# A dense mask as a penalty on ScalarE and TensorE, and the sum of 16 gathered rows on VectorE

## What was changed

In the dense part the rank is now spread one tick ahead; ScalarE makes a penalty of it, `relu(16384 * (16.5 - rank))` in bf16, zero for what is kept; TensorE adds it to the score through the identity matrix, with the score's sign turned, so that `exp(-x)` is zero where masked. VectorE's mask is gone. For gathered heads VectorE goes on folding, 16 rows to 8, 4, 2 and then, in two additions, into the key row and the value row; TensorE's sum and ScalarE's two copies are gone, and a slot is free when VectorE has done the last addition. The three folds of a head run in three successive periods, the last additions at the end of the third.

```diff
-E_SLOTS = 3
+E_SLOTS = 2
+R_SLOTS = 2
+FAR = 16384.0
# GpSimd, before a gather into a used slot
-                            pool.wait_ge(small_use.filled, small_use.after(("kv", *GATHERS[i - SLOTS])))
+                            pool.wait_ge(folded, i - SLOTS + 1)
# ScalarE
-                    nc.scalar.activation(e_ring[:, k % E_SLOTS, :], s_bank[:, 0:CH], ACT.Exp).then_inc(e_ready, 1)
+                    nc.scalar.activation(e_ring[:, k % E_SLOTS, :], s_bank[:, 0:CH], ACT.Exp, scale=-1.0
+                                         ).then_inc(e_ready, 1)
+                k = dense_at(x, -1)
+                if k is not None:
+                    act.wait_ge(m_ready, k + 1)
+                    ring_free(act, s_ready, k - R_SLOTS + 1)
+                    nc.scalar.activation(r_ring[:, k % R_SLOTS, :], m_bank[:, 0:CH], ACT.Relu, bias=far_cut,
+                                         scale=-FAR).then_inc(r_ready, 1)
...
-                else:
-                    nc.scalar.copy(vals[:, g % TILES, h, :], small[:, DIM:ROW])
-                    nc.scalar.copy(k_nat[:, h % 2, :], small[:, 0:DIM]).then_inc(small_use.drained, 1)
# VectorE
-                    nc.vector.scalar_tensor_tensor(e, m_bank[:, 0:CH], CUT, e, ALU.is_gt, ALU.mult
-                                                   ).then_inc(masked, 1)
...
-                nc.vector.tensor_tensor(rows[:, at, 0:FOLDED, :], rows[:, at, 0:FOLDED, :],
-                                        rows[:, at, FOLDED:TOP, :], ALU.add).then_inc(halved, 1)
+                nc.vector.tensor_tensor(rows[:, at, 0:n, :], rows[:, at, 0:n, :], rows[:, at, n:2 * n, :], ALU.add
+                                        ).then_inc(folding, 1)          # n = 8, 4, 2
+            def last_rows(g, h):
...
+                dve.wait_ge(folding, len(FOLDS) * (i + 1))
+                plain(dve)
+                nc.vector.tensor_tensor(k_nat[:, h % 2, :], rows[:, at, 0, 0:DIM], rows[:, at, 1, 0:DIM], ALU.add)
+                nc.vector.tensor_tensor(vals[:, g % TILES, h, :], rows[:, at, 0, DIM:], rows[:, at, 1, DIM:], ALU.add
+                                        ).then_inc(folded, 1)
...
-                    elif i == 1 and summing and not dense_head(g, new[0]):
-                        halve(g, new[0])
-                    elif i == 4 and summing and not dense_head(g, new[1]):
-                        halve(g, new[1])
+                    elif i in (1, 2, 3) and summing and not dense_head(g, new[0]):
+                        fold_rows(g, new[0], FOLDS[i - 1])
+                    elif i in (4, 5, 6) and summing and not dense_head(g, new[1]):
+                        fold_rows(g, new[1], FOLDS[i - 4])
# TensorE
+                    pe.wait_ge(r_ready, k + 1)
+                    nc.tensor.matmul(s_bank[:, 0:CH], ident_b[:], r_ring[:, k % R_SLOTS, :], start=False, stop=True
+                                     ).then_inc(s_ready, 1)
...
-                for j in range(FOLDED):
-                    mm = nc.tensor.matmul(small[:, 0:ROW], ident[:], rows[:, slot(g, h), j, :], start=(j == 0),
-                                          stop=(j == FOLDED - 1))
-                mm.then_inc(small_use.filled, 1)
```

More of the change, by code:

```diff
@@ L42 @@
 TOP = 16
-FOLDED = TOP // 2
+FOLDS = (8, 4, 2)
 KEYDIM = 32
@@ L106 @@
 GATHERS = [(g, h) for g in range(ALL_TILES) for h in gather_heads(g)]
+KEYS_OF = [(g, s) for g in range(ALL_TILES) for s in range(HEADS // 2)]
+KEYS_AT = {key: i for i, key in enumerate(KEYS_OF)}
 GATHER_AT = {key: i for i, key in enumerate(GATHERS)}
@@ L112 @@
 DENSE_TICKS = len(DENSE_UNITS) * KEY_CHUNKS
-DENSE_LAG = 3
+DENSE_LAG = 2
+CHUNK_TICKS = len(DENSE_HEADS) * KEY_CHUNKS
 DENSE = []
-for _k in range(DENSE_TICKS):
-    DENSE += [_k] + [None] * DENSE_LAG * ((_k + 1) % (len(DENSE_HEADS) * KEY_CHUNKS) == 0)
+for _k in range(0, DENSE_TICKS, CHUNK_TICKS):
+    DENSE += [None, *range(_k, _k + CHUNK_TICKS)] + [None] * DENSE_LAG
 SCAN = []
@@ L179, in make_plan @@
         if k < len(DENSE):
-            units = len(DENSE_HEADS) * KEY_CHUNKS + DENSE_LAG
+            units = 1 + CHUNK_TICKS + DENSE_LAG
             n = DENSE_FROM + k // units
@@ L282, in small_steps @@
             summing = g < ALL_TILES
-            out += [("kv", g, 2 * s), ("kv", g, 2 * s + 1), ("keys", g, s)] if summing else []
+            if summing:
+                out += [("kv", g, h) for h in (2 * s, 2 * s + 1) if dense_head(g, h)] + [("keys", g, s)]
             out += [("o", *divmod(a[0] - 1, 4))] if a[0] else []
@@ L347, in program @@
         mean_w, wout = mean_wout[0:DIM, :], mean_wout[DIM:P, :]
-        one_eps = sb("one_eps", [P, 1])
-        ln_eps = sb("ln_eps", [P, 1])
+        biases = sb("biases", [P, 3])
+        one_eps, ln_eps, far_cut = (biases[:, i:i + 1] for i in range(3))
         w_eff = sb("w_eff", [P, STRIDE, DIM])
@@ L442, in program @@
         e_ring = sb("e_ring", [P, E_SLOTS, CH])
+        r_ring = sb("r_ring", [P, R_SLOTS, CH], BF16)
         t_ring = sb("t_ring", [P, TABLE_SLOTS, TABLE_PART, ROW])
@@ L503, in program @@
         weighted_odd = sem("weighted_odd")
-        halved = sem("halved")
+        folding = sem("folding")
+        folded = sem("folded")
         max_ready = sem("max_ready")
@@ L512, in program @@
         m_ready = sem("m_ready")
-        masked = sem("masked")
+        r_ready = sem("r_ready")
         summed = sem("summed")
@@ L755, in scan_tick @@
                 act.wait_ge(lam2_ready, u + 1)
-                nc.scalar.activation(z_r[u % 2], z_r[u % 2], ACT.Ln, bias=one_eps[:], scale=-1.0
+                nc.scalar.activation(z_r[u % 2], z_r[u % 2], ACT.Ln, bias=one_eps, scale=-1.0
                                      ).then_inc(z_log, 1)
@@ L839, in row_copy @@
                 full_small(("kv", g, h))
[L840 to L844, removed]
-                else:
-                    nc.scalar.copy(vals[:, g % TILES, h, :], small[:, DIM:ROW])
-                    nc.scalar.copy(k_nat[:, h % 2, :], small[:, 0:DIM]).then_inc(small_use.drained, 1)
+                act.wait_ge(weight_ready, g + 1)
+                z = zinv[:, g % AHEAD, h:h + 1]
+                nc.scalar.mul(vals[:, g % TILES, h, :], small[:, DIM:ROW], z)
+                nc.scalar.mul(k_nat[:, h % 2, :], small[:, 0:DIM], z).then_inc(small_use.drained, 1)
             def step(at, periods):
@@ L863, in gap @@
                             weigh(g, new[0], weighted_even)
-                        elif i == 3:
+                        elif i == 3 and dense_head(g, new[0]):
                             row_copy(g, new[0])
@@ L867, in gap @@
                             weigh(g, new[1], weighted_odd)
-                        elif i == 6:
+                        elif i == 6 and dense_head(g, new[1]):
                             row_copy(g, new[1])
@@ L928, in _ @@
             nc.vector.memset(upad[:, 0:TAPS - 1], 0.0)
-            nc.vector.memset(one_eps[:], 1.0 + DECAY_EPS)
-            nc.vector.memset(ln_eps[:], LN_EPS)
+            nc.vector.memset(one_eps, 1.0 + DECAY_EPS)
+            nc.vector.memset(ln_eps, LN_EPS)
+            nc.vector.memset(far_cut, FAR * CUT)
             dve.wait_ge(weights_in, 16 * len(loads))
@@ L1124, in find_a @@
                         apart[:].rearrange("p d s k -> p s d k"),
+                        top_v[:].rearrange("p (s h) j -> p s h j", s=2)[:, :, last_two, 0:1].broadcast_to(by_side),
                         sims[:].rearrange("p (s h) k -> p s h k", s=2)[:, :, last_two, :],
-                        top_v[:].rearrange("p (s h) j -> p s h j", s=2)[:, :, last_two, 0:1].broadcast_to(by_side),
                         ALU.subtract))
@@ L1208, in compare @@
                 if k == 0 and g >= AHEAD:
-                    dve.wait_ge(small_use.drained, small_use.after(("kv", g - AHEAD, HEADS - 1)))
+                    dve.wait_ge(small_use.filled, small_use.after(("keys", g - AHEAD, HEADS // 2 - 1)))
                 after(nc.vector.tensor_tensor(
@@ L1298, in rank, with fold_rows @@
                     RANK_PIECES[what](g, k)
-            def halve(g, h):
-                at = slot(g, h)
-                if h % 2:
+            def fold_rows(g, h, n):
+                at, i = slot(g, h), GATHER_AT[g, h]
+                if n < FOLDS[0]:
+                    dve.wait_ge(folding, len(FOLDS) * i + FOLDS.index(n))
+                elif h % 2:
                     dve.wait_ge(weighted_odd, ODD_AT[g, h] + 1)
@@ L1305, in halve @@
                     dve.wait_ge(weighted_even, EVEN_AT[g, h] + 1)
-                nc.vector.tensor_tensor(rows[:, at, 0:FOLDED, :], rows[:, at, 0:FOLDED, :],
-                                        rows[:, at, FOLDED:TOP, :], ALU.add).then_inc(halved, 1)
+                plain(dve)
+                nc.vector.tensor_tensor(rows[:, at, 0:n, :], rows[:, at, 0:n, :], rows[:, at, n:2 * n, :], ALU.add
+                                        ).then_inc(folding, 1)
+            def last_rows(g, h):
+                at, i = slot(g, h), GATHER_AT[g, h]
```

(63 more changed lines are left out.)

## The program it belongs to

```python
def _pk(x, Wq_pk, pk_keys):
    q = (x @ Wq_pk).reshape(b, n, P, HEADS, DIM_KEY).transpose(2, 0, 1, 3, 4)
    sim = jnp.einsum('pbnhd,pkhd->pbnhk', q, pk_keys)          # 2 sides, 64 keys each
    scores, idx = jax.lax.top_k(sim, PK_TOPK)                  # 16
    index = (idx[0][..., :, None] + 64 * idx[1][..., None, :]).reshape(b, n, HEADS, 256)
    score = (scores[0][..., :, None] + scores[1][..., None, :]).reshape(b, n, HEADS, 256)
    final_scores, pk_idx = jax.lax.top_k(score, FINAL_TOPK)    # 16 of 4,096 pairs
    return jax.nn.softmax(final_scores, -1), jnp.take_along_axis(index, pk_idx, axis=-1)

kv_scores, indices = _pk(x, Wq_pk, pk_keys)
ind = indices + head * 4096
k = jnp.einsum('bnhk,bnhkd->bnhd', kv_scores, keys_table[ind])
v = jnp.einsum('bnhk,bnhkd->bnhd', kv_scores, values_table[ind])
attn = softmax(causal(q @ k))
out = (attn @ v) @ Wo                                          # 8 heads of 64
```

## Baseline

| | before |
|---|---|
| median of 3 runs | 5410.67 us (5403.39 to 5416.29) |
| the profiled execution, its span | 5407.95 us, 5406.1 us |
| GpSimd busy | 3838.0 us, 71% |
| TensorE matmul busy | 3769.9 us, 70% |
| VectorE busy | 3567.8 us, 66% |
| ScalarE busy | 2953.1 us, 55% |
| longest wait of GpSimd, before its first gather | 211.3 us |
| dense mask (L1067), VectorE | 640 of 550 ns, 352.0 us |
| copies of keys and values out of PSUM, ScalarE, of 2,000 to 4,000 us | 217 and 207 ns each |
| chain of waits | VectorE 27%, TensorE 22%, GpSimd 21%, issue 14%, ScalarE 13% |

### One profiled run, no edit

How to read it: one execution, slowest core, us unless ns; L and a number is a source line. 1 busy time by engine, 2 the same in 40 slices (tenths; PEclk the granted TensorE clock), 3 DMA queues, 4 the chain that set the end, 5 groups by cost and what they waited for, 6 DMA issues and landing times.

```text
span 5406.1 us, 66079 instructions
## 1 busy us (share of the span) xinstructions
PE 3769.9 (70%) x16088; PEld 2291.1 (42%) x16088; DVE 3567.8 (66%) x12821; ACT 2953.1 (55%) x7782; POOL 3838.0 (71%) x3654
## 2 busy tenths in 40 slices
PE   5345555668778867777788867777788846667766
PEld 2123333334445434445445534435445534444545
DVE  5687768877887687767777688767777745512211
ACT  4357545665565565575574565575575534434443
POOL 0377777777757677777777577777777777777773
PEclk6566666669879869868878868868879967878766
DMA  5244334342333343342343343342342222222220
GB/s 124 69 119 124 96 93 111 102 117 77 99 90 76 93 120 89 90 119 71 87 116 78 86 119 93 84 119 78 82 113 69 66 57 64 65 57 68 57 52 24
DMA packets 219537, 474.61 MB, mean 88 GB/s; under 512 B 76996, under 2 KB 89988, under 8 KB 218116
## 3 DMA queue, kind: packets, MB, share of 16 engines
q0 software_dynamic: 116736, 239.31, 17.4%
q1 hardware_dynamic: 102422, 231.08, 15.9%
HBM read 450.06 MB, written 20.05 MB: 87 GB/s over the span
## 4 chain that ended last, share of the span: by engine, by line
DVE 27%; PE 22%; POOL 21%; issue 14%; ACT 13%; DMA 2%; DVEq 1%; SPq 0%; POOLq 0%; ACTq 0%
POOL rows L684 21%; ACT rows L835 7%; PE small L1574 4%; DVE arena L1057 4%; PE wide L1542 3%; PE acc L1472 3%; PE s_bank L1484 2%; PE small L1558 2%; DVE arena L1046 2%; DVE arena L1040 2%; DVE hot_f L1224 2%; PE wide L1551 2%; DVE e_ring L1067 2%; PE wide L1410 1%; DVE rows L1306 1%
## 5 line engine op out<-in xcount | busy, mean ns | idle before, releaser
L684 POOL DMA_INDIRECT rows<-in_tables,row_i x3648 | 3837.5, 1052 | 1492.7 <-issue 1489.0
L835 ACT ACTIVATE rows<-rows,weight 128x128 f32<-128x128 f32 x3648 | 1088.9, 390 | 326.4 <-DMA rows<-in_tables,row_i 325.8
L1484 PE MATMUL s_bank<-turned_parts,select 128*128 128x384 bf16 x1920 | 480.8, 365 | 341.2 <-ACT e_ring L779 339.2
L1457 PE MATMUL ysum<-arena,fold 128*64 128x384 f32 x768 | 462.9, 696 | 272.6 <-DVE arena L1040 269.1
L1574 PEld LDWEIGHTS small<-rows,ident 128*128 128x128 f32 x3648 | 615.6, 261 | 58.0 <-issue 56.0
L1574 PE MATMUL small<-rows,ident 128*128 128x128 f32 x3648 | 628.6, 345 | 14.9 <-DVE rows L1306 14.7
L1472 PE MATMUL acc<-e_ring,t_ring 128*128 128x384 f32 x1280 | 601.6, 555 | 12.5 <-issue 12.5
L1306 DVE TENSOR_TENSOR rows<-rows 128x1024 f32<-128x1024 f32 x228 | 278.3, 1220 | 491.5 <-ACT rows L835 491.3
L1542 PE MATMUL wide<-k_t,q_t 64*128 64x512 f32 (+3 forms) x960 | 456.0, 594 | 94.4 <-issue 78.3
L1551 PE MATMUL wide<-ident,prob 128*128 128x128 f32 x1440 | 287.5, 346 | 312.6 <-ACT prob L821 312.0
L1067 DVE SCALAR_TENSOR_TENSOR e_ring<-m_bank,e_ring 128x384 f32<-128x384 f32 x640 | 352.0, 550 | 226.5 <-ACT e_ring L779 101.5
(11 more groups left out here) (175 smaller groups left out, 5672.4 us busy)
## 6 DMA issues: line engine op xcount, KB each, us to landing
b_ring<-bc_rows SPq DMA_DIRECT2D x192, 384.0 KB
c_ring<-bc_rows SPq DMA_DIRECT2D x192, 384.0 KB
rows<-in_tables,row_i POOLq DMA_INDIRECT x3648
t_ring<-in_dense_tables SPq DMA_DIRECT2D x160, 256.0 KB
bc_rows<-bc_f SPq DMA_DIRECT2D x48, 384.0 KB
arena<-in_x SPq DMA_DIRECT2D x11, 1024.0 KB, 9.9
arena<-in_x SPq DMA_DIRECT2D x3, 896.0 KB, 12.9
out<-out_s SPq DMA_DIRECT2D x36, 32.0 KB
```

The costliest lines, as they stand in the source:

```text
L684: nc.gpsimd.indirect_dma_start(rows[:, i % SLOTS, j, :], None, tables, bass.IndirectOffsetOnAxis(ap=row_i[:, g % AHEAD, at:at + 1], axis=0 ...
L835: last = nc.scalar.mul(rows[:, at, j, :], rows[:, at, j, :], weight[:, g % AHEAD, h, j:j + 1])
L1457: nc.tensor.matmul(ysum[DIM:P, 0:CH], fold[:], cy_r[u % 2], start=(p == 0), stop=(p == PAIRS - 1)).then_inc(y_summed, 1)
L1484: mm = nc.tensor.matmul(s_bank[:, 0:CH], select[:, c, :], turned_parts[:, n % 2, d, i, :], start=(i == 0), stop=(i == 2))
```

## On the chip

The edit cost 2.4% of the run time.

The change is slower: 5,542.15 us (5,535.49 to 5,548.62) against 5,413.48, ratio 1.0239 with a 95% interval of 1.0218 to 1.026. Slower was forecast, but at 5,435 us; the time lies above the range.

The account below looks back on a forecast made before the run. The prediction took GpSimd to bound the kernel where the change acts. From 5,411 us it added 80 for contention and took off 50 for shorter stalls, giving about 5,435 us, with a range of 5,330 to 5,510 us.

Parts of the forecast that it names:

- GpSimd bounds the kernel where the change acts: On GpSimd, 3,648 gathers at 1.352 us give 4,932 us; with the 211 us before the first gather, 5,143 us.
- can only shorten the stalls: With nothing moved onto GpSimd, little of TensorE's 629 us can show, except as shorter stalls, clearest beside the token projections.
- 190 us of real stalls: GpSimd's 1,492.7 us idle, less 211 of start and 1,094 of issue gaps, leaves only some 190 us.
- 50 us back: Gain from shorter GpSimd stalls: 50 of 190 us, limited by a busier ScalarE and an even head's slot freed later.
- TensorE's relief: 628.6 us of row sums leave TensorE; the opposing case had this remove most stalls, 120 us gain, about 5,330 us.
- None of that is on GpSimd.: Row sums, penalty matmuls, Relus, 352 us of masks removed and 290 us of folds added all lie on other engines.
- The fold's duration by width: On VectorE, later folds and two additions were scaled from 1.22 us for 1,024 columns: 1.27 us a head, 290 us.
- Contention, 80 us: Gathers beside SBUF-to-SBUF folds run slower: another 1.27 us of folding costs GpSimd about 0.35 us a head, 228 times.
- The dense ticks: In the dense part, 640 masks (352 us) leave VectorE, ScalarE gets 640 Relus (314 us), TensorE 640 penalty matmuls.

## Review

### Why the prediction was wrong

The direction was right and the size was not: 5,435 us forecast, about 24 above the kernel before, and 5,542 measured, 129 above it. (The forecast's own terms, 5,411 + 80 - 50, add up to 5,441.) The main cause of the outcome is the later folds, which TensorE and ScalarE had done the work of before and which now take VectorE's time. With the product that uses the exponential put back to two ticks behind the scores, and nothing else altered, the changed kernel took 5,489 us, still 76 more than before; the penalty alone, with the product two ticks behind, took no longer than the kernel before (5,418.72 us), so the 76 us are the folds. The other 53 us are the shorter distance between the exponential and the product that uses it, a term that the forecast left out. Without that term the time would have lain inside the forecast's range, but by luck: its 80 us of cost stood for slower gathers, and those came to 7 us.

**"GpSimd bounds the kernel where the change acts", and what is not on GpSimd "can only shorten the stalls".** This step failed. The 190 us of real stalls were read as a reserve that could shrink. GpSimd stands still until a slot comes back, and here more work on the engines behind it lengthened the stalls: from 1,277.7 to 1,396.2 us of waits, 118 of the span's 128 us. The forecast gave 50 us back instead. TensorE's relief was not worthless: with the eight matmuls a head put back on constants, awaited by nobody, the changed kernel took 34 us longer (5,575.73). The added work on VectorE outweighed it.

**"None of that is on GpSimd."** Added up, VectorE's busy time hardly changed (3,567.8 to 3,552.1 us), since 352 us of masks go and 351 us of later folds come (155.2 + 95.4 + 50.3 + 49.7):

```profile
L1312 DVE TENSOR_TENSOR rows<-rows 128x512 f32<-128x512 f32 x228 | 155.2, 681 | 23.3 <-DVE hot_f L1216 3.1 <-DVE natural L1279 3.1 <-DVE cand L1162 1.8
L1312 DVE TENSOR_TENSOR rows<-rows 128x256 f32<-128x256 f32 x228 | 95.4, 418 | 33.9 <-DVE hot_f L1216 4.1 <-DVE top_v L1140 3.1 <-DVE row_i L1229 2.8
L1324 DVE TENSOR_TENSOR k_nat<-rows 128x64 f32<-128x64 f32 x228 | 50.3, 221 | 31.0 <-DVE rows L1312 5.5 <-DVE sims L1135 4.3 <-DVE hot_f L1271 3.8
L1325 DVE TENSOR_TENSOR vals<-rows 128x64 f32<-128x64 f32 x228 | 49.7, 218 | 0.0
```

But they don't lie in the same place. Up to 1,200 us no mask runs, and there the folds are pure addition on an engine that was busy 702 of 900 us: between 300 and 1,200 us 624 gathers became 597, about 27 times 1.44 us, or 39 us. Idle additions of the same widths in the kernel before, with nothing else waiting for them and TensorE's clock at its old 0.63, brought the same window down to 590 gathers and the kernel to 5,585.6 us. So in that stage VectorE's added time is enough for the loss, and adding up over the whole kernel hid it. For the later stages, where the masks are gone, it is argued and not shown: there were no idle additions beside a VectorE without masks.

**The fold's duration by width.** It was estimated at 0.62, 0.35 and 0.3 us, 1.27 us a head. Measured were 681, 418, 221 and 218 ns, 1.54 us: a narrow instruction doesn't shrink in proportion. The Trainium skill, "VectorE: DVE Perf Modes", in the section on the TRN2 errata, gives (N + 151) / 0.96 ns for an f32 addition of N columns, checked there at 512 and 2,048; by it an estimate is 691, 424 and 224 ns for 512, 256 and 64 columns, and the trace agrees within 3%.

**Contention, 80 us.** It was drawn from one gather of 1.35 us beside one fold. It did not come: the gathers' sum went from 3,837.5 to 3,844.9 us, 7 us. Idle additions in the kernel before gave 32 us (1,061 ns a gather against 1,052). What lengthened that one gather was not found, nor why the two sums differ. The Trainium skill, "SBUF — State Buffer", section "Who interferes with whom", says that an addition with both inputs in SBUF meets GpSimd only where GpSimd reads, and infers that writing descriptors is not such a case; the 7 us agree with that, and the 32 us leave it open.

**The dense ticks.** The forecast moved 352 us of masks away and added 314 us of Relus (371 measured) without looking at the order. The change also put the table product one tick behind the scores where it had been two (`dense_at(x, 2)` became `dense_at(x, 1)`, in lines of the diff that the excerpt leaves out). This term stood at nothing in the forecast. The penalty alone, with the product one tick behind, took 5,512.77 us, 98 more than the kernel before; with the product two ticks behind again it took 5,418.72 us, ratio 1.0006 (0.9996 to 1.0015). In the whole change the same edit is worth 53 us. One tick behind, the product starts only after the exponential it waits for, and the next scores after the product. Two ticks behind, TensorE still waits for the exponential, ahead of the scores, but does the product meanwhile: in the whole change its idle time ahead of product and scores together falls from 730 to 598 us (729.6 + 0.0 to 57.0 + 540.6).

**Explanations that fell.** The granted clock did fall, from 0.765 to 0.708, and in the first stage from 0.63 to 0.52, the lower of the two levels (1.2 of 2.4 GHz) nearly throughout, once the row sums were gone. But with the same matmuls put back on constants the clock was 0.63 there again and the window still held 597 gathers, and the kernel took 5,575.73 us. In that stage the clock is not the cause; for later stages it stays open whether it costs something. The late release of a slot is where the waits end. It is not needed for the loss: the idle additions, with slots freed by TensorE as before, cost 173 us, more than the 140 of the folds without the penalty. Handing the slot back sooner did not help either: the folds without the penalty took 5,640.81 us with all folds of a head run at once, 86 us more than spread out. But that also made VectorE idle 68 us more between folds that wait for each other, so how much the late release adds stays open.

### What to carry to other kernels

When a producer stalls on buffers that its consumers hand back, ask whether its stalls are the consumers' pace, and charge any work added to a consumer, stage by stage, not over the whole kernel: work removed in one stage need not pay for work added in another. When a step leaves a software pipeline, don't pull the consumer closer by that step without looking at what it then waits for: here a distance of two ticks instead of one was worth 53 to 94 us, and it needed no more buffers. Work taken off an engine and put on another is priced at both ends: the 629 us of matmuls were worth some 34 us on TensorE, and the additions that replaced them cost more on VectorE.

### What was not expected of the hardware

Additions that nothing else waits for, 357 us of them (157.3 + 96.5 + 102.7), cost 173 us on a VectorE that was 66% busy, and 390 us of Relus that nothing else waits for cost 48 us on a ScalarE that was 55% busy: in this kernel, whose engines work in a fixed order, the idle share was no free reserve. With matmuls on constants TensorE's granted clock rose again, from 0.708 to 0.779, without any gain in time.
